# Two transformer blocks on one core: the end of the causal attention moved to DVE, and the experts' tokens turned one expert ahead

## The chip, the cores and the metric

The kernel runs on one NeuronCore of a Trainium2 chip. Its engines work side by side, each through its own list of instructions, and meet only at semaphores: PE (TensorE, matrix products), DVE (VectorE), ACT (ScalarE), POOL (GpSimd), and SP (SyncE), which here only issues transfers between HBM and SBUF. SBUF is the working memory; PE writes its results to eight banks of PSUM, which POOL cannot read. The metric is the device time of one execution, in microseconds, as a median of runs. One further execution was recorded by the hardware profiler.

## The reference

The input is x of 16 batches of 256 tokens by 128 features. Two blocks follow each other, each of the form x + s * silu-gate: s comes from attention, the gate from a feed-forward part.

```python
xn = layernorm(x)
s = windowed_attention(xn, W_qkv, W_out)      # 16 heads of 8, window of 32 keys
g = silu(experts(xn, wg, W1, b1, W2, b2))     # top-1 of 8 experts, 128 -> 512 -> 128, gelu
x = x + s * g
xn = layernorm(x)
q, k, v = split_heads(xn @ Wq.T), split_heads(xn @ Wk.T), split_heads(xn @ Wv.T)
sim = where(causal, q @ k.T / sqrt(8), -max)
e = exp(sim - max(sim))
attn = e / (sum(e) + exp(denom_bias))
s = (attn @ v) @ Wo.T + bo
g = silu(coupled_network(xn))                 # three cycles of a small network on all tokens
x = x + s * g
```

In the experts' part each token goes to the row `slot = expert * capacity + rank` of a buffer, each expert (641 rows at most, padded to 672) is computed on its own rows, and each token's result is gathered back.

## The kernel before, in words

The order of the work is written out by hand, engine by engine: five functions, one for each engine, and every wait in them names a semaphore and a count. No scheduler moves anything. An engine waits at its first unfulfilled wait, whatever stands behind it.

The stages, in order of time: layer norm and routing (to about 30 us in the profile); windowed attention for batches 0 to 7 (`windowed(0, HALF)`), while POOL scatters the tokens to the experts' rows in HBM; the eight experts; windowed attention for batches 8 to 15, while POOL gathers the experts' results back, 128 rows a transfer; the coupled network; the causal attention for 16 batches. The helpers `each` and `each_late` run the middle iterations in a hardware loop and write out the first and last ones; `age` is 0 in the first iterations, `left` is 0 in the last one, `par` is the half of the double buffer.

The experts' stage: SP loads an expert's weights `W1s` and `W2s` (L456, L457, 256 KB each) and its token rows `EB` (L460, 336 KB, from `xin_rows`) once the second product of the expert two before has ended, and stores the result `YB` to `y_rows` (L451). All these lie in the tile BIG, but for YB, which lies in GATES. PE first turns the token rows by six transposes into PSUM bank pair 0 (L933), and DVE copies them to `EBT` (L1552). Then PE makes the first product, eight matrix products of 336 columns (L944); ACT applies gelu to each (L1234). The second product (L952, 24 of them) starts when the last gelu is done; DVE adds the bias (L1557). Each fp32 product shows as two instructions in the trace. The first turn of expert 0 stands behind the last copy of windowed attention's batch 7 by ACT (L1110), which itself follows PE's projection (L717).

The causal attention: for each batch n six units of scores (L856, with the mask L862) go through DVE's maximum (L1494), ACT's exponential (L1172) and DVE's transposition (L1505). The products with the values and the sums for the denominator, `values(n, par, u)` (L879), come in three portions, u = 2, 3 and 4, and stand behind the scores of the same numbers of the next batch. ACT then copies both halves of the result out of PSUM (`keep_sums`: numerators L1186, denominators plus bias L1187), DVE inverts the denominators in three steps (`invert`: L1514, L1518, L1522), POOL multiplies (`scale`, L612), PE projects (`project`, L891), ACT copies the result out (`keep_out`, L1193), and POOL adds `bo`, multiplies by the gate and adds x (`finish`: L617, L621, L627). SP stores the batch (L484). For the last batch, n = 15, nothing else is left to do beside this sequence but the rest of batches 13 and 14.

## Time and profile before

| What | Value |
|---|---|
| median of 3 runs | 608.26 us (608.24 to 608.61) |
| profiled execution, its own time | 609.36 us |
| profiled execution, span from first to last instruction | 607.6 us |
| mean granted PE clock in it | 0.942 of full speed |
| busy over the span | PE 83%, DVE 74%, ACT 66%, POOL 41% |
| shares of the chain that ended last | PE 47%, DVE 25%, issue 10%, POOL 8%, ACT 7%, DMA 1% |

The busy shares are averages over stages that differ: in the experts' stage DVE is almost idle and PE almost full, in the causal attention DVE is almost full. The chain that ended last is followed back from the last instruction through whatever released each step, so a stage is bound by what stands in it there. The profile calls a time in which an engine waited for nothing it can name "issue".

### The profile page before, as it was taken

The page shows a single profiled execution, that of the slowest core. Times are in us where ns is not written, and L with a number is a line of the kernel's source. Part 1 is how long each engine was busy: PE and PEld are TensorE (multiplying, and loading weights), DVE is VectorE, ACT ScalarE, POOL GpSimd, SP SyncE. Part 2 cuts the span into 40 slices and gives each one's busy share as a digit, 9 for nine tenths or more (in the row PEclk, how much of TensorE's full clock was granted, in tenths as well). Part 3 has the DMA queues.
Part 4 walks back from the last instruction along what each step waited for, and adds up shares of the span by engine and source line. Part 5 has one row for each costly group of instructions (what it writes and reads, how often), then busy time and mean ns, then how long its engine had stood idle before and what let it go on. Part 6 is the DMA issues. An engine that isn't in the chain of part 4 may idle for free.

```text
span 607.6 us, 19724 instructions
## 1 busy us (share of the span) xinstructions
PE 504.8 (83%) x8006; PEld 350.6 (58%) x8006; DVE 447.2 (74%) x857; ACT 401.8 (66%) x1157; POOL 248.3 (41%) x258
## 2 busy tenths in 40 slices
PE   3979976889898878676699997798999989999872
PEld 2957765677677667565532223455666656666551
DVE  6699996121112159899898888989999999999970
ACT  1269992323422489676487779688888888887850
POOL 5327720000000068886440000545566666667533
PEclk9999996799999979877699999799999999999987
DMA  9511130024322111110055520000000000000000
GB/s 275 156 50 56 54 103 2 1 81 126 114 81 81 47 46 38 29 33 6 2 120 123 109 64 1 2 3 2 12 11 18 9 9 9 9 11 15 11 11 26
DMA packets 27422, 29.68 MB, mean 49 GB/s; under 512 B 4833, under 2 KB 19170, under 8 KB 27362
## 3 DMA queue, kind: packets, MB, share of 16 engines
q1 hardware_dynamic: 25314, 24.64, 15.3%
q0 software_dynamic: 2048, 4.20, 2.4%
q8 instruction: 43, 0.70, 0.5%
q14 instruction: 17, 0.14, 0.1%
HBM read 12.84 MB, written 9.70 MB: 37 GB/s over the span
## 4 chain that ended last, share of the span: by engine, by line
PE 47%; DVE 25%; issue 10%; POOL 8%; ACT 7%; DMA 1%; DVEq 0%; POOLq 0%; ACTq 0%
PE ps L879 12%; PE ps L952 7%; PE ps L856 7%; DVE MX L1494 5%; DVE BIG L1505 5%; PE ps L944 4%; POOL BIG L526 4%; PE ps L988 3%; ACT BIG L1234 3%; DVE BIG L1445 3%; PE ps L684 2%; DVE MX L1430 2%; DVE XN L1326 2%; PE ps L1006 2%; PE ps L764 2%
## 5 line engine op out<-in xcount | busy, mean ns | idle before, releaser
L1172 ACT ACTIVATE PRS<-ps,MX 128x32 f32<-128x32 f32 (+5 forms) x384 | 103.6, 431 | 17.0 <-DVE MX L1494 16.9
L1494 DVE TENSOR_REDUCE MX<-ps 128x4 f32<-128x512 f32 (+7 forms) x128 | 92.1, 739 | 15.3 <-PE ps L862 15.3
L856 PE MATMUL ps<-kz,qy 64*128 64x384 f32 (+7 forms) x512 | 86.0, 449 | 5.0 <-POOL qy L594 2.7
L526 POOL DMA_INDIRECT BIG<-y_rows,SLOT x32 | 31.0, 968 | 141.7 <-DMA y_rows<-GATES 132.9
L1234 ACT ACTIVATE BIG<-ps,b 128x336 f32<-128x336 f32 x64 | 33.2, 541 | 56.0 <-PE ps L944 54.3
L1557 DVE TENSOR_TENSOR GATES<-ps,b 112x384 f32<-112x384 f32 x16 | 8.9, 558 | 82.9 <-PE ps L952 82.9
L879 PE MATMUL ps<-BIG,Vbd 128*32 128x256 f32 (+7 forms) x1024 | 55.7, 295 | 16.8 <-DVE BIG L1505 16.8
L1505 DVE STREAM_TRANSPOSE BIG<-PRS 128x512 f32<-128x512 f32 (+2 forms) x96 | 61.3, 665 | 0.0
L1172 ACT ACTIVATE XNS<-ps,MX 128x256 f32<-128x256 f32 (+1 forms) x128 | 47.6, 518 | 15.7 <-DVE MX L1494 15.7
L856 PEld LDWEIGHTS ps<-kz,qy 64*128 64x128 f32 x512 | 41.6, 190 | 22.4 <-issue 14.8
L879 PE MATMUL ps<-BIG,cf 128*32 128x256 f32 (+7 forms) x1024 | 52.4, 290 | 0.0
L952 PE MATMUL ps<-BIG 128*112 128x128 f32 x384 | 43.9, 274 | 6.1 <-ACT BIG L1234 6.1
L592 POOL TENSOR_TENSOR kz<-qkT,cf 128x512 f32<-128x512 f32 x16 | 16.7, 1042 | 78.6 <-ACT qkT L1161 78.6
L879 PEld LDWEIGHTS ps<-BIG,Vbd 128*32 128x32 f32 x1024 | 27.0, 110 | 37.5 <-issue 17.3
L952 PEld LDWEIGHTS ps<-BIG 128*112 128x112 f32 x384 | 42.3, 177 | 10.3 <-issue 5.3
L1430 DVE TENSOR_REDUCE MX<-ps 128x16 f32<-128x1024 f32 x32 | 38.1, 1192 | 7.4 <-PE ps L752 7.4
L944 PE MATMUL ps<-BIG 128*128 128x336 f32 x128 | 39.6, 464 | 4.0 <-DVE BIG L1552 2.3
L517 POOL DMA_INDIRECT xin_rows<-XN,SLOT x32 | 31.4, 980 | 25.5 <-DVE SLOT L1401 16.0
L603 POOL TENSOR_TENSOR Vbd<-GATES,cf 128x1024 f32<-128x1024 f32 x16 | 34.6, 2160 | 11.5 <-ACT GATES L1180 11.5
L752 PEld LDWEIGHTS ps<-kz,qy 64*128 64x128 f32 x512 | 36.9, 205 | 2.9 <-ACT qy L1085 1.9
L1445 DVE STREAM_TRANSPOSE BIG<-PRS 128x896 f32<-128x896 f32 (+1 forms) x32 | 36.7, 1148 | 2.2 <-ACT PRS L1105 1.8
L752 PE MATMUL ps<-kz,qy 64*128 64x128 f32 (+1 forms) x512 | 37.0, 289 | 1.4 <-ACT qy L1085 1.4
(160 smaller groups left out, 1133.7 us busy)
## 6 DMA issues: line engine op xcount, KB each, us to landing
BIG<-BIG SPq DMA_DIRECT2D x48, 128.0 KB, 2.3
BIG<-in_L_ffn_W_dram SPq DMA_DIRECT2D x16, 256.0 KB, 3.5
xin_rows<-zeros SPq DMA_DIRECT2D x1, 2688.0 KB
BIG<-xin_rows SPq DMA_DIRECT2D x8, 336.0 KB, 4.8
y_rows<-GATES SPq DMA_DIRECT2D x8, 336.0 KB, 2.9
X<-in_L_attn_x_dram SPq DMA_DIRECT2D x4, 512.0 KB, 6.3
out_dram<-OB SPq DMA_DIRECT2D x16, 128.0 KB, 1.8
b<-in_L_ffn_b_dram SPq DMA_DIRECT2D x1, 512.0 KB, 4.9
```

The lines of the kernel that those rows point to most:

```text
L526: pool.indirect_dma_start(G[:, t, :], None, y_rows, bass.IndirectOffsetOnAxis(SLOT[:, t:t + 1], 0)).then_inc(gathered[c], 16)
L752: last = pe.matmul(both, q, kz[r:r + 64, par, :, k0:k0 + kn], start=False, stop=True, skip_group_check=True, tile_position=(r, 0))
L856: pe.matmul(both, q, kz[r:r + 64, par, :, 0:kn], start=(at == 0), stop=False, skip_group_check=True, tile_position=(r, 0))
L879: last = pe.matmul(psO[32 * g:32 * g + 32, part * S + q0:part * S + S], w, PT1[:, par, g, kb, q0:S], start=first and part == 0, stop=True, ...
L944: pe.matmul(PS[1 + (k % 4) // 2][:, k % 2, 0:C2], W1s[:, par, P * f:P * f + P], EBT[:, par, C2 * h:C2 * h + C2], start=True, stop=True).th ...
L952: t = pe.matmul(PS[3][0:ER, h, D * i:D * i + D], HT[:, f, at:at + ER], W2s[:, par, f, :], start=(f == 0), stop=(f == FC - 1))
L1172: last = act.activation(PR1[slot][:, to:to + kn], PS[slot][:, i, src:src + kn], ACT.Exp, bias=MX1[:, slot, j, i, g:g + 1])
L1234: act.activation(HT[:, f, C2 * h:C2 * h + C2], PS[1 + (k % 4) // 2][:, k % 2, 0:C2], ACT.Gelu, bias=b1[:, ds(FC * e + f, 1)]).then_inc(moe ...
L1430: dve.tensor_reduce(MX[:, u, :], PS[u][:, :, :].rearrange("p g (j k) -> p (g j) k", k=64), AX.X, ALU.max, negate=True).then_inc(A.largest_ ...
L1445: dve.transpose(PT0[:, par, :, 224 * u:224 * u + 224 + 32 * u], PR[:, u, :, 32 - 32 * u:S]).then_inc(A.turned, 1)
L1494: a = dve.tensor_reduce(MX1[:, slot, j, :, :], PS[slot][:, :, at:at + 2 * kn].rearrange("p i (g k) -> p i g k", g=2), AX.X, ALU.max, negat ...
L1505: a = dve.transpose(PT1[:, par, :, 0:j + 1, 32 * j:32 * j + 32], PR1[slot][:, 2 * at:2 * at + 4 * kn].rearrange("p (g k q) -> p g k q", g= ...
```

## The change

It has three parts.

1. The experts. Token rows are turned one expert ahead: the six transposes of expert e + 1 stand on PE between the first and the second product of expert e, those of expert 0 in front of the last projection of windowed batch 7. DVE's copies move with them. On SP, from expert 1 on, the token rows are loaded ahead of the weights.
2. The last batch of the causal attention. The multiplication by the inverse denominators and the three last steps (add `bo`, times gate, plus x) are done by DVE, which reads PE's results directly from the PSUM banks. ACT's two copies for this batch (L1186, and the last L1193) fall away, and so do four instructions of POOL.
3. In the last iteration the portion u = 4 of the values of batch 14 stands behind the last unit of scores instead of in front of it.

```diff
 SP         def expert(e, par, age, left):
             after(sp, moe["down"], 2 * e - 2)
-            sp.dma_start(W1s[:, par, :], ...)
-            sp.dma_start(W2s[:, par, :, :], ...)
             if age == 0:
+                sp.dma_start(W1s[:, par, :], ...)
+                sp.dma_start(W2s[:, par, :, :], ...)
                 sp.wait_ge(scattered, 16 * TILES)
             sp.dma_start(EB[:, par, :, :], ...).then_inc(rows_in[par], 16)
+            if age:
+                sp.dma_start(W1s[:, par, :], ...)
+                sp.dma_start(W2s[:, par, :, :], ...)
 SP         def keep(n, par, age, left):
-            sp.wait_ge(L1.fin_ready, n + 1)
+            if left:
+                sp.wait_ge(L1.fin_ready, n + 1)
+            else:
+                sp.wait_ge(L1.last_steps, 3)
 POOL           if not left:
                     scale(n - 1, 1 - par)
                     finish(n - 2, par)
-                    scale(n, par)
                     finish(n - 1, 1 - par)
-                    finish(n, par)
 PE     windowed:
+                    if not left and not begin:
+                        turn_tokens(0, 0)
                     if not left:
                         project(A, w_out0, n, par)
 PE     causal:
-                        if u in A.KEYS_AT and age:
+                        if u in A.KEYS_AT and age and (left or u < 4):
                             values(n - 1, 1 - par, u)
                     if not left:
+                        values(n - 1, 1 - par, 4)
                         project(n - 2, par)
 PE     def turn_tokens(e, par):
+            pe.wait_ge(rows_in[par], arrived(e, par))
+            after(pe, moe["cols"], 2 * e)
+            ...                                   # the six transposes, as before
 PE     def expert(e, par, age, left):
             ...                                   # the first product
+            if left:
+                turn_tokens(e + 1, 1 - par)
             for h in (0, 1):
                 pe.wait_ge(moe["gelu"], 8 * e + 8)
 ACT                if not left:
                     keep_out(n - 2, par)
-                    keep_sums(n, par)
+                    keep_last_sums(n, par)        # L1187 alone
                     keep_out(n - 1, 1 - par)
-                    keep_out(n, par)
 DVE    def finish_last(n, par):                   # behind the last invert
+            dve.wait_ge(A.inverses_made, n + 1)
+            dve.wait_ge(A.o_ready, n)
+            dve.tensor_tensor(oT[:, par, :], psO[:, 0:S], RD[:, par, :], ALU.mult).then_inc(A.o_ready, 1)
+            c = Chain(dve, A.last_steps)
+            rows = SG[:, par, 0:2, :]
+            dve.wait_ge(A.fin_ready, n - 1)
+            dve.wait_ge(A.out_made, n + 1)
+            c.link(dve.tensor_tensor(rows, psX[:, 0:S]..., bo[:, :]..., ALU.add))
+            c.link(dve.tensor_tensor(rows, rows, XN[:, 2 * n:2 * n + 2, :], ALU.mult))
+            dve.wait_ge(stored[par], 16 * (n // 2))
+            dve.tensor_tensor(OB[:, par, :, :], X[:, 2 * n:2 * n + 2, :], rows, ALU.add).then_inc(A.last_steps, 1)
 DVE    def expert(e, par, age, left):
+            if age == 0 and par == 0:
+                keep_tokens(e, par)               # the two copies L1552
+            if left:
+                keep_tokens(e + 1, 1 - par)
```

The change has a line number for each line of its own, so the same instruction stands under another number in it: L933 becomes L942, L944 becomes L958, L952 becomes L968, L717 becomes L722.

PE from the last windowed batch of the first half into experts 0 and 1, before (L933 the turning, L944 and L952 the first and second product of an expert):

```order
L772 MATMUL ps<-BIG,cf 32x32 x4
L717 MATMUL ps<-w_out,oT 128x128 x2
L933 MATMUL ps<-cf,BIG 128x112 x6
L944 MATMUL ps<-BIG 128x336 x8
L952 MATMUL ps<-BIG 112x128 x24
L933 MATMUL ps<-cf,BIG 128x112 x6
L944 MATMUL ps<-BIG 128x336 x8
L952 MATMUL ps<-BIG 112x128 x24
```

Here an expert's turning, its first and its second product follow each other without mixing. The same place in the change:

```order
L777 MATMUL ps<-BIG,cf 32x32 x4
L942 MATMUL ps<-cf,BIG 128x112 x6
L722 MATMUL ps<-w_out,oT 128x128 x2
L958 MATMUL ps<-BIG 128x336 x8
L942 MATMUL ps<-cf,BIG 128x112 x6
L968 MATMUL ps<-BIG 112x128 x24
L958 MATMUL ps<-BIG 128x336 x8
L942 MATMUL ps<-cf,BIG 128x112 x6
L968 MATMUL ps<-BIG 112x128 x24
```

The turning of expert 0 has moved in front of the projection, and the turning of each later expert in front of the second product of the one before.

SP's transfers for the last two looped and written-out experts, before (L456 and L457 the weights, L460 the token rows, L451 the store of results):

```order
L168 COMPARE_AND_BRANCH
L456 DMA BIG<-in_L_ffn_W_dram 128x512
L457 DMA BIG<-in_L_ffn_W_dram 128x512
L460 DMA BIG<-xin_rows 112x768
L451 DMA y_rows<-GATES 112x768
L456 DMA BIG<-in_L_ffn_W_dram 128x512
L457 DMA BIG<-in_L_ffn_W_dram 128x512
L460 DMA BIG<-xin_rows 112x768
```

Each expert's rows stand behind its own 512 KB of weights. And in the change (L461 the token rows, L464 and L465 the weights, L452 the store):

```order
L169 COMPARE_AND_BRANCH
L461 DMA BIG<-xin_rows 112x768
L464 DMA BIG<-in_L_ffn_W_dram 128x512
L465 DMA BIG<-in_L_ffn_W_dram 128x512
L452 DMA y_rows<-GATES 112x768
L461 DMA BIG<-xin_rows 112x768
L464 DMA BIG<-in_L_ffn_W_dram 128x512
L465 DMA BIG<-in_L_ffn_W_dram 128x512
```

The token rows now follow the store of the expert two before directly, with no weights between.

The end of DVE's list before, the last unit's transposition and the two inversions (L1514, L1518, L1522 of batch 14, then of batch 15):

```order
L1505 STREAM_TRANSPOSE BIG<-PRS 128x4x6x32
L1505 STREAM_TRANSPOSE BIG<-XNS 128x4x5x32
L1514 STREAM_TRANSPOSE DT<-XTS 128x256
L1518 RECIPROCAL RC<-DT 128x32
L1522 STREAM_TRANSPOSE RD<-RC 128x256
L1514 STREAM_TRANSPOSE DT<-XTS 128x256
L1518 RECIPROCAL RC<-DT 128x32
L1522 STREAM_TRANSPOSE RD<-RC 128x256
```

DVE's work ends here, and ACT, POOL and PE finish the batch. And in the change:

```order
L1526 STREAM_TRANSPOSE BIG<-PRS 128x4x6x32
L1526 STREAM_TRANSPOSE BIG<-XNS 128x4x5x32
L1535 STREAM_TRANSPOSE DT<-XTS 128x256
L1539 RECIPROCAL RC<-DT 128x32
L1543 STREAM_TRANSPOSE RD<-RC 128x256
L1535 STREAM_TRANSPOSE DT<-XTS 128x256
L1539 RECIPROCAL RC<-DT 128x32
L1543 STREAM_TRANSPOSE RD<-RC 128x256
L1550 TENSOR_TENSOR oT<-ps,RD 128x256
L1556 TENSOR_TENSOR GATES<-ps,bo 128x256
L1558 TENSOR_TENSOR GATES<-GATES,XN 128x256
L1560 TENSOR_TENSOR OB<-X,GATES 128x256
```

Four instructions have come behind the last inversion, one in place of POOL's L612 and three in place of its last L617, L621 and L627.

## Rows read from the trace of the kernel before

**Rows 1.** chain of waits, one looped expert: start us, us, engine and line.

```profile
154.39 5.50 PE ps L952 x48
...
160.43 0.52 DVE BIG L1552
...
161.06 4.80 PE ps L944 x16
...
166.65 5.49 PE ps L952 x48
```

**Rows 2.** timeline of that expert: start us, us, engine, line; SPq issues transfers.

```profile
159.72 0.74 PE L933 MATMUL ps<-cf,BIG 112*128 112x112 f32 x6
...
160.64 0.35 SPq L451 DMA_DIRECT2D y_rows<-GATES  x1
...
161.27 0.36 SPq L456 DMA_DIRECT2D BIG<-in_L_ffn_W_dram  x1
...
162.35 0.36 SPq L460 DMA_DIRECT2D BIG<-xin_rows  x1
```

**Rows 3.** windows over six expert periods, busy us (instructions) by engine, PE clock.

```profile
129.96:203.01 73.05, 65.05 (x420) 52.88 (x420) 11.71 (x24) 24.98 (x49) 0.00 (x0) 1.00 0.30 89
```

**Rows 4.** timeline from the first half's last projection to expert 0.

```profile
107.69 1.22 PE L717 MATMUL ps<-w_out,oT 128*128 128x128 f32 x4 [1.90 <-DVE oT L1423]
...
109.47 1.38 PE L933 MATMUL ps<-cf,BIG 112*128 112x112 f32 x6 [0.56 <-ACT BIG L1110]
...
110.98 6.19 PE L944 MATMUL ps<-BIG 128*128 128x336 f32 x16
...
112.54 1.28 ACT L1234 ACT_TABLE_LOAD   x1 [3.13 <-PE ps L944]
```

**Rows 5.** windows, same columns, while expert 0 starts.

```profile
111.00:114.00 3.00, 3.00 (x6) 1.88 (x7) 0.40 (x1) 1.44 (x2) 0.00 (x0) 0.52 0.00 0
```

**Rows 6.** transfers issued 158 to 170: tile, count, KB, us to landing.

```profile
y_rows<-GATES SPq DMA_DIRECT2D x1, 336.0 KB, 2.8
BIG<-xin_rows SPq DMA_DIRECT2D x1, 336.0 KB, 5.4
```

**Rows 7.** transfers issued 161.2 to 161.5: first load of weights, 256 KB.

```profile
BIG<-in_L_ffn_W_dram SPq DMA_DIRECT2D x1, 256.0 KB, 3.3
```

**Rows 8.** transfers issued 80 to 92: rows of experts 0 and 1.

```profile
BIG<-xin_rows SPq DMA_DIRECT2D x2, 336.0 KB, 4.1
```

**Rows 9.** windows around the last scores and the last values.

```profile
582.50:588.20 5.70, 2.85 (x74) 2.06 (x66) 5.70 (x8) 3.81 (x12) 1.46 (x2) 1.00 0.08 23
...
588.80:592.00 3.20, 3.20 (x48) 2.09 (x44) 0.56 (x2) 0.00 (x0) 2.17 (x4) 0.54 0.02 5
```

**Rows 10.** timeline of the last batch's end.

```profile
594.14 0.38 ACT L1186 ACTIVATE XTS<-ps 128x256 f32<-128x256 f32 x1 [6.29 <-PE ps L879]
594.42 0.47 ACT L1187 ACTIVATE XTS<-ps,ebias 128x256 f32<-128x256 f32 x1
...
596.32 0.72 POOL L612 TENSOR_TENSOR oT<-XTS,RD 128x256 f32<-128x256 f32 x1 [3.62 <-DVE RD L1522]
...
597.09 0.71 PE L891 MATMUL ps<-w_out,oT 128*128 128x128 f32 x4 [2.38 <-POOL oT L612]
...
601.28 0.72 POOL L627 TENSOR_TENSOR OB<-X,GATES 128x256 f32<-128x256 f32 x1 [0.18 <-POOL GATES L621]
```

**Rows 11.** groups of DVE instructions by form: busy us, mean ns.

```profile
L1423 DVE TENSOR_TENSOR oT<-ps,RD 128x256 f32<-128x256 f32 x16 | 6.2, 389 | 0.1
...
L1389 DVE TENSOR_TENSOR GATES<-GATES 128x256 f32<-128x256 f32 x1 | 0.4, 426 | 0.0
```

**Rows 12.** timeline, two operands from SBUF on DVE beside one on POOL.

```profile
245.12 1.27 POOL L539 TENSOR_TENSOR BIG<-BIG 128x512 f32<-128x512 f32 x1
245.31 1.62 DVE L1338 SCALAR_TENSOR_TENSOR XN<-XN,BIG 128x512 f32<-128x512 f32 x1
...
258.99 0.68 DVE L1338 SCALAR_TENSOR_TENSOR XN<-XN,BIG 128x512 f32<-128x512 f32 x1
```

More of the change, by code:

```diff
@@ L129, in __init__ @@
         self.v_taken = sem(f"{name}_v_taken")
+        self.last_steps = sem(f"{name}_last_steps")
         self.v_ready = sem(f"{name}_v_ready")
@@ L455, in expert @@
                 after(sp, moe["down"], 2 * e - 2)
-                sp.dma_start(W1s[:, par, :], w1_dram[:, ds(e * FF, FF)]).then_inc(experts_in[par], 16)
-                sp.dma_start(W2s[:, par, :, :], w2_dram[:, ds(e * FC, FC), :]).then_inc(experts_in[par], 16)
                 if age == 0:
+                    sp.dma_start(W1s[:, par, :], w1_dram[:, ds(e * FF, FF)]).then_inc(experts_in[par], 16)
+                    sp.dma_start(W2s[:, par, :, :], w2_dram[:, ds(e * FC, FC), :]).then_inc(experts_in[par], 16)
                     sp.wait_ge(scattered, 16 * TILES)
@@ L461, in expert @@
                              ).then_inc(rows_in[par], 16)
+                if age:
+                    sp.dma_start(W1s[:, par, :], w1_dram[:, ds(e * FF, FF)]).then_inc(experts_in[par], 16)
+                    sp.dma_start(W2s[:, par, :, :], w2_dram[:, ds(e * FC, FC), :]).then_inc(experts_in[par], 16)
                 if age:
@@ L923, in causal, with arrived, turn_tokens @@
                     each_late(pe, step)
-            windowed(0, HALF)
-            def expert(e, par, age, left):
-                arrived = 16 * (e // 2 + 1) if isinstance(e, int) else even(e, par) + 16
-                pe.wait_ge(rows_in[par], arrived)
+            def arrived(e, par):
+                return 16 * (e // 2 + 1) if isinstance(e, int) else even(e, par) + 16
+            def turn_tokens(e, par):
+                pe.wait_ge(rows_in[par], arrived(e, par))
                 after(pe, moe["cols"], 2 * e)
@@ L936, in expert @@
                         t.then_inc(moe["turned"], 1)
-                pe.wait_ge(experts_in[par], 2 * arrived)
+            windowed(0, HALF)
+            def expert(e, par, age, left):
+                pe.wait_ge(experts_in[par], 2 * arrived(e, par))
                 for f in range(FC):
@@ L1187, in keep_sums, with keep_last_sums @@
                     act.activation(OS[:, par, S:2 * S], psO[:, S:2 * S], ACT.Identity, bias=ebias[:, 0:1]).then_inc(A.sums_kept, 1)
+                def keep_last_sums(n, par):
+                    act.wait_ge(A.pv_made, n + 1)
+                    act.activation(OS[:, par, S:2 * S], psO[:, S:2 * S], ACT.Identity, bias=ebias[:, 0:1]).then_inc(A.sums_kept, 1)
                 def keep_out(n, par):
@@ L1488, in causal @@
                 A = L1
+                psO, psX = PS[3][:, 0, :], PS[3][:, 1, :]
                 def largest(n, par, u):
@@ L1523, in invert, with finish_last @@
                                       .broadcast_to([P, JB * HG, HD])).then_inc(A.inverses_made, 1)
+                def finish_last(n, par):
+                    dve.wait_ge(A.inverses_made, n + 1)
[5 more added lines that the diff above has]
+                    dve.wait_ge(A.out_made, n + 1)
+                    c.link(dve.tensor_tensor(rows, psX[:, 0:S].rearrange("p (t d) -> p t d", d=D),
+                                             bo[:, :].unsqueeze(1).broadcast_to([P, 2, D]), ALU.add))
+                    c.link(dve.tensor_tensor(rows, rows, XN[:, 2 * n:2 * n + 2, :], ALU.mult))
+                    dve.wait_ge(stored[par], 16 * (n // 2))
+                    dve.tensor_tensor(OB[:, par, :, :], X[:, 2 * n:2 * n + 2, :], rows, ALU.add).then_inc(A.last_steps, 1)
                 def step(n, par, age, left):
@@ L1540, in step @@
                             invert(n, par, part)
+                        finish_last(n, par)
                 each_late(dve, step)
@@ L1545, in _, with keep_tokens @@
             windowed(0, HALF)
-            def expert(e, par, age, left):
+            def keep_tokens(e, par):
                 for h in (0, 1):
@@ L1552, in expert @@
                     dve.tensor_copy(EBT[:, par, C2 * h:C2 * h + C2], PS[0][:, h, 0:C2]).then_inc(moe["cols"], 1)
+            def expert(e, par, age, left):
+                if age == 0 and par == 0:
+                    keep_tokens(e, par)
+                if left:
+                    keep_tokens(e + 1, 1 - par)
                 after(dve, y_stored[par], 16 * (e // 2) if isinstance(e, int) else even(e, par))
```

## The prediction

> **What bounds the kernel now.** I read the chain of waits first, over the whole span and then stage by stage, because the busy shares mix stages with different limits. In the experts' stage the chain is on PE: second product, turning, first product, second product, with one copy of DVE and the last gelu between them [rows 1]. The windows say the same: over six expert periods PE is busy 65.05 of 73.05 us at full clock, and DVE 11.71, ACT 24.98 [rows 3]. One period is 73.05 / 6 = 12.18 us. So what leaves PE's path here shortens the kernel one for one, as the stage behind starts from the last expert's store. The second place is the end of the last batch, where five engines hand one piece of work to each other and nothing lies beside it [rows 10]. The third place, the last scores, I read in the windows: DVE is busy all 5.70 of 5.70 us there [rows 9].
>
> All sums are against the profiled execution's own 609.36 us (span 607.6 and 1.8 around it); it is 1.10 above the median of 608.26, and I carry the difference over at the end.
>
> **The experts, if the rows are there in time.** In the looped expert the second product ends at 154.39 + 5.50 = 159.89 (call this moment E). Then the turning's tail, DVE's copy (0.52) and its hand-over keep PE from the first product until 161.06, 1.17 us after E. The first product takes 4.80, to 165.86; the last gelu is done 0.67 later and the second product starts at 166.65 [rows 1]. In the change the turning stands in that last gap of 166.65 - 165.86 = 0.79, in which PE waited for ACT. It takes 0.74 [rows 2]: it fits. DVE's copies then lie beside the second product. So each of the seven steps from one expert to the next loses what stands between E and the first product, 1.17 less some 0.04 of ordinary issue: 1.13. Seven times 1.13 is 7.9 us. The second product would start 5.59 behind E (4.80 + 0.79).
>
> **Expert 0.** Its turning goes from 109.47 to before the projection at 107.69, where PE waits for DVE anyway; it takes 1.38 at half clock. The first product may then start at 109.47, when ACT's copy is done, instead of 110.98: 1.51 us. The rows of expert 0 were issued before 92 and needed 4.1 us, so they are there [rows 8]. What decides the second product of expert 0 is ACT: it loads its gelu table when the first result arrives (112.54, 1.28 us) and then does eight gelus, so it moves with the first product [rows 4]. The bounds: PE is near half clock there, 0.52 from 111 to 114 [rows 5]. If the clock rises no earlier than now, more of the first product runs slow, PE ends up behind ACT, and only about 0.7 stays. If it rises earlier, because PE has no pause in front, the projection (1.22 at half, 0.71 at full clock in [rows 10]) and the first result gain too, about 2.6 in all. I take 1.5.
>
> **Are the rows there in time?** This is the step with the least certainty. For experts 2 to 7 the token rows are needed at E + 4.80, and they cannot be asked for before the second product at E has ended. SP issues the store at 160.64 = E + 0.75 and its next transfer at 161.27 = E + 1.38 [rows 2]. The store lands 2.8 us after issue [rows 6], at E + 3.55. The next in line, now the weights with 256 KB, lands 3.3 after issue [rows 7], at E + 4.68, which is 1.13 for 256 KB. The rows have 336 KB, so 1.13 x 336 / 256 = 1.48 behind the store: E + 5.03. With the spread of the transfers, up to about E + 5.5. So PE would wait 0.2 to 0.7 beyond E + 4.80, then turn (0.74) and start the second product at E + 5.8 to 6.3 instead of 5.59. I take E + 6.04, 0.45 late, six times: 2.7 us given back. The ends: nothing, if the rows land by E + 4.8, and the case of the rival below. The weights now come last, but are not needed until the next expert, E + 11, and land where the rows land now, at 162.35 + 5.4 = E + 7.9 [rows 2, 6]. So the stage gives 7.9 - 2.7 = 5.2, and with expert 0 6.7 us.
>
> **The last batch.** Before: values end, ACT copies both halves from 594.14 to 594.89, the inversion on DVE and its hand-over take 1.43 to 596.32, POOL multiplies, PE projects from 597.09 for 0.71, and POOL, which first finishes batch 14, ends at 601.28 + 0.72 = 602.00 [rows 10]. After: ACT copies only the denominators, 594.14 + 0.47; the inversion takes 1.43, to 596.04; DVE multiplies from PSUM, 0.39 as L1423 of the same shape does, to 596.43; a hand-over of 0.05 and the projection of 0.71 bring 597.19; then three DVE steps at 0.43 (L1389, both operands in SBUF, same shape [rows 11]) with some 0.05 of waits, 598.53. Saved: 602.00 - 598.53 = 3.47; I take 3.5. SP has stored batch 14 by then: POOL's part for it starts when ACT's copy is done and ends some 2.5 us later, near 597.7. The bounds are 2.7, if one DVE step waits for a whole POOL step of 0.72, and 5.2, if the clock below is kind.
>
> Here a port can speak against the change. The trace shows it: DVE's step L1338 with two operands from SBUF takes 0.68 alone, but 1.62 when it starts 0.19 behind a POOL instruction of 1.27, as if it had stood until POOL was done [rows 12]. The Trainium skill says so as well ("SBUF — State Buffer", section "Who interferes with whom"): such a DVE instruction and a GpSimd instruction that reads SBUF exclude each other, and the second one stands still. The trace agrees, with the 1.62. Two of the three last DVE steps have both operands in SBUF, and POOL's last step for batch 14 ends near 597.7, when the first of these comes up at 597.66. By the row as by the rule that costs 0.0 to 0.7; I keep it in the bound.
>
> **The last scores.** Moving the portion of values behind the last scores lets PE end those scores about 1.5 us earlier. DVE, which takes them up, has no gap in that stretch [rows 9], so its last transposition, for which the last values wait, comes no earlier. The portion itself is needed by ACT only after the last exponential. I take 0; the bounds are -0.3 and +0.3.
>
> **The clock.** In the last values PE is granted 0.54 of full speed from 588.8 to 592 [rows 9], some 3.2 us that would otherwise have taken 1.7. The end of the kernel moves forward by about 7 us, and so the low stretches may fall elsewhere, here and in windowed attention: I give this plus or minus 1.5 and no mean.
>
> **The sum.** 609.36 - 1.5 - 7.9 + 2.7 - 3.5 + 0 = 599.2. Against the median: 608.26 - 10.2 = 598.1 us.
>
> **Rivals.**
> - Rows in time: the transfers behind a store run faster than I reckon, or start earlier, and nothing of the 7.9 is lost. 608.26 - 12.9 = 595.4. For it: the lateness is only a few tenths of a microsecond. Against it: even E + 5.03 is late. Chance 0.2.
> - Rows as late behind their issue as now: 5.4 us [rows 6], because the weights issued behind them share the engines. They land at E + 1.38 + 5.4 = E + 6.78, the second product starts 2.0 later than 5.59, six times 12.0, and the sum is -1.5 - 7.9 + 12.0 - 3.5 = -0.9: 607.4, almost no change. Against it: the first weights, in the same place, needed 3.3. Chance 0.05.
> - Slower: the three transfers are served as one and end together at E + 7.9, where the last of them ends now. PE then stands in front of a finished gelu until E + 8.6, 3.0 late, six times 18, and the time is 608.26 - 12.9 + 18 = 613.4. The point from which the change is slower: rows later than E + 7.0, as 12.9 / 6 = 2.15 beyond E + 4.85. Against it: the transfers now land one after the other, 2.8, 3.3 and 5.4 behind their issues. Chance 0.04.
> - The clock or the port takes most of the gain at the ends: expert 0 at 0.7, the last batch at 2.7, PE slow for one more stretch of the last values and of windowed attention (1.7 each), rows at E + 5.5: 608.26 - 0.7 - 7.9 + 4.2 - 2.7 + 3.4 = 604.6. Chance 0.13.
>
> My forecast has the remaining 0.58, with a range of its own of 596 to 601. The range for 8 in 10 takes in most of the first rival and part of the last: 594.3 to 602.8. A change of under 0.2% (1.2 us) can't be told from none. Faster: my case, the first rival and the last, and part of the second, 0.93; same 0.03; slower 0.04.
>
> **What would show it.** The period of an expert in the chain: 11.5 with the rows somewhat late, 11.1 in time, over 12.2 if I am wrong about the transfers. The idle time of PE before the turning, released by a transfer, gives the lateness directly; before the first product there should be none, and DVE's copies should have no one waiting for them. Expert 0's first product should start within 0.1 of the end of ACT's copy. In the end of the last batch, DVE's last step should be over 4.4 us after the last values, against 7.9 now. The last transposition of DVE should come as long after the last but one scores as before. The prediction is wrong if the rows land later than E + 6, or if the stages behind the experts do not move forward with them.

## The result, and the profile after

| | before | changed |
|---|---|---|
| median of the first runs | 608.25 us (4 runs, 606.68 to 608.61) | 597.33 us (4 runs, 597.07 to 601.85) |
| ratio, with its 95% interval | | 0.984 (0.9804 to 0.9877) |
| profiled execution, own time / span | 609.36 / 607.6 us | 597.33 / 595.5 us |
| once more, beside the experiments | 608.80 us (11 runs, 606.21 to 612.58) | 600.57 us (6 runs, 598.66 to 604.88), ratio 0.9877 (0.984 to 0.9913) |

The change makes the kernel faster, by 8.2 to 10.9 us. The forecast was 598.1 (range 594.3 to 602.8), so both medians lie in the range. But its terms were not all right, and errors of both signs cancelled. Each ratio is an estimate of its own, and can differ by up to 0.002 from the quotient of the two medians.

The page of the changed kernel, its part on the chain that ended last (shares of the span, by engine and by line):

```profile
PE 43%; DVE 27%; issue 9%; POOL 7%; ACT 6%; DMA 6%; SPq 1%; DVEq 0%; ACTq 0%; POOLq 0%
PE ps L886 12%; PE ps L968 7%; PE ps L863 7%; DVE MX L1515 5%; DVE BIG L1526 5%; DMA BIG<-xin_rows 4%; POOL BIG L533 4%; PE ps L1004 3%; DVE BIG L1465 2%; DVE MX L1450 2%; PE ps L689 2%; DVE XN L1346 2%; PE ps L1022 2%; PE ps L1018 2%; DVE PRS L1457 2%
```

A line stands here that was not there before: the transfer of the token rows, `DMA BIG<-xin_rows`, with 4% of the span. The chain of waits shows how it got there, in one looped expert (start us, us, what):

```profile
131.66 0.57 DVE GATES L1601
...
132.39 0.37 SPq L452
...
133.04 4.14 DMA BIG<-xin_rows
...
137.30 0.79 PE ps L942 x6
138.09 5.26 PE ps L968 x48
...
144.89 4.19 DMA BIG<-xin_rows
...
149.21 0.79 PE ps L942 x6
150.00 5.26 PE ps L968 x48
```

Between two second products (L968) of the chain there is no first product and no gelu any more, as in [rows 1], but the store's issue, the transfer of the rows and the turning (L942). The timeline of the same expert (start us, us, engine, line, what; in brackets PE's idle time and what ended it):

```profile
131.46 4.69 PE L958 MATMUL ps<-BIG 128*128 128x336 f32 x16
...
132.39 0.37 SPq L452 DMA_DIRECT2D y_rows<-GATES  x1
...
133.04 0.34 SPq L461 DMA_DIRECT2D BIG<-xin_rows  x1
...
137.30 0.79 PE L942 MATMUL ps<-cf,BIG 112*128 112x112 f32 x6 [1.16 <-DMA BIG<-xin_rows]
```

PE ended the first product at 136.15 and stood until the rows landed at 137.18. Nothing stands in front of the first product: DVE's copy is gone from there.

The timeline of the last batch's end, which answers to [rows 10]:

```profile
586.39 0.47 ACT L1208 ACTIVATE XTS<-ps,ebias 128x256 f32<-128x256 f32 x1 [6.30 <-PE ps L886]
586.89 0.45 DVE L1535 STREAM_TRANSPOSE DT<-XTS 128x256 f32<-128x256 f32 x1 [5.26 <-ACT XTS L1208]
...
588.24 0.42 DVE L1550 TENSOR_TENSOR oT<-ps,RD 128x256 f32<-128x256 f32 x1
...
588.72 0.71 PE L898 MATMUL ps<-w_out,oT 128*128 128x128 f32 x4 [1.77 <-DVE oT L1550]
589.25 0.72 POOL L634 TENSOR_TENSOR OB<-X,GATES 128x256 f32<-128x256 f32 x1 [0.18 <-POOL GATES L628]
589.54 0.42 DVE L1556 TENSOR_TENSOR GATES<-ps,bo 128x256 f32<-128x256 f32 x1 [0.87 <-PE ps L898]
590.00 0.43 DVE L1558 TENSOR_TENSOR GATES<-GATES,XN 128x256 f32<-128x256 f32 x1
590.46 0.42 DVE L1560 TENSOR_TENSOR OB<-X,GATES 128x256 f32<-128x256 f32 x1
```

The last values end at 586.36, DVE's last step at 590.88: 4.52 us, against 594.12 to 602.00, 7.88 us, before. Laid end to end, the two traces differ like this (us):

| stretch | before | changed | less by |
|---|---|---|---|
| start to expert 0's first product | 110.98 | 108.19 | 2.79 |
| expert 0's first product to its second | 6.90 | 6.07 | 0.83 |
| second product of expert 0 to that of expert 7 | 85.13 | 81.60 | 3.53 |
| from there to the last values | 385.24 | 384.63 | 0.61 |
| last values | 5.87 | 5.87 | 0 |
| last values to the last compute instruction | 7.88 | 4.52 | 3.36 |
| from there to the end of the span | 5.6 | 4.6 | 1.0 |
| sum | 607.6 | 595.5 | 12.1 |

### The profile page after: what moved, and what is told of

Its sections match the earlier page's. It is cut to its first block, busy times and chain, and to the rows that moved or that the text cites. A ratio compares the mean times of both kernels' runs of the same rounds, so it can differ in the third digit from the quotient of the medians.

```text
span 595.5 us, 19724 instructions
## 1 busy us (share of the span) xinstructions
PE 493.8 (83%) x8006; PEld 342.4 (57%) x8006; DVE 449.7 (76%) x861; ACT 400.3 (67%) x1155; POOL 245.8 (41%) x254
## 4 chain that ended last, share of the span: by engine, by line
PE 43%; DVE 27%; issue 9%; POOL 7%; ACT 6%; DMA 6%; SPq 1%; DVEq 0%; ACTq 0%; POOLq 0%
PE ps L886 12%; PE ps L968 7%; PE ps L863 7%; DVE MX L1515 5%; DVE BIG L1526 5%; DMA BIG<-xin_rows 4%; POOL BIG L533 4%; PE ps L1004 3%; DVE BIG L1465 2%; DVE MX L1450 2%; PE ps L689 2%; DVE XN L1346 2%; PE ps L1022 2%; PE ps L1018 2%; DVE PRS L1457 2%
## 5 line engine op out<-in xcount | busy, mean ns | idle before, releaser
L863 PEld LDWEIGHTS ps<-kz,qy 64*128 64x128 f32 x512 | 41.3, 189 | 23.1 <-issue 14.7
L968 PE MATMUL ps<-BIG 128*112 128x128 f32 x384 | 43.4, 273 | 0.9 <-ACT BIG L1254 0.7
L968 PEld LDWEIGHTS ps<-BIG 128*112 128x112 f32 x384 | 42.4, 177 | 1.6 <-ACT BIG L1254 1.6
L1119 ACT ACTIVATE PRS<-ps,MX 128x32 f32<-128x32 f32 (+1 forms) x128 | 28.1, 306 | 19.3 <-DVE PRS L1457 18.9
L958 PE MATMUL ps<-BIG 128*128 128x336 f32 x128 | 37.9, 448 | 0.9 <-ACT BIG L1126 0.6
L1590 DVE COPY BIG<-ps 128x336 f32<-128x336 f32 x16 | 7.4, 502 | 40.9 <-PE ps L942 40.9
```

The costliest lines, as they stand in the source:

```text
L863: pe.matmul(both, q, kz[r:r + 64, par, :, 0:kn], start=(at == 0), stop=False, skip_group_check=True, tile_position=(r, 0))
L958: pe.matmul(PS[1 + (k % 4) // 2][:, k % 2, 0:C2], W1s[:, par, P * f:P * f + P], EBT[:, par, C2 * h:C2 * h + C2], start=True, stop=True).th ...
L968: t = pe.matmul(PS[3][0:ER, h, D * i:D * i + D], HT[:, f, at:at + ER], W2s[:, par, f, :], start=(f == 0), stop=(f == FC - 1))
```

## Experiments

All are timed beside runs of the kernel before on the same chip; the last one was run only once. The periods are read from the chain of waits, from one second product to the next (seven of them, the last without a turning).

| kernel | median us | ratio to before (95%) | six periods, mean | last |
|---|---|---|---|---|
| changed (second time) | 600.57 | 0.9877 (0.984 to 0.9913) | 11.92 | 10.48 |
| end of the last batch alone | 605.03 | 0.9945 (0.9922 to 0.9968) | 12.18 | 12.08 |
| experts' part alone | 605.25 | 0.9935 (0.9907 to 0.9963) | 12.18 | 10.48 |
| weights ahead of rows | 618.91 | 1.0173 (1.0139 to 1.0207) | 14.78 | 10.48 |
| expert 0 turned late | 602.51 | 0.9881 (0.9845 to 0.9916) | 12.27 | 10.48 |
| portion of values in its old place | 601.11 | 0.9866 (0.983 to 0.9902) | 11.92 | 10.48 |
| rows a whole expert ahead | 593.72 | 0.9756 (0.9725 to 0.9786) | 10.79 | 10.73 |
| weights issued when the rows have landed | 594.75 | 0.9777 (0.9748 to 0.9806) | 11.21 | 10.48 |
| rows ahead of the store, first time | 593.55 | 0.9766 (0.9731 to 0.9802) | 10.79 | 10.73 |
| rows ahead of the store, second time | 593.91 | 0.9762 (0.9729 to 0.9796) | 10.79 | 10.73 |
| rows ahead of the store, gelu table loaded early | 593.98 | 0.975 (0.9719 to 0.9781) | 10.79 | 10.74 |
| POOL kept busy at the end | 604.68 (one run) | | 11.95 | 10.48 |

**The two large parts, each alone.** For the end of the last batch the kernel before gets `finish_last`, `keep_last_sums` and SP's new wait, as in the diff of the change; for the experts' part it gets `turn_tokens`, `keep_tokens` and SP's new order.

> The kernel before with the last batch's end alone changed (DVE scales and sums from the banks). Theory: the parts add up, and this one is worth what its steps are shorter, 7.88 us behind the last values becoming 4.52, so 3.4 us, about 604.9. Rival: the end of the program also gets shorter by the 1.0 us by which it did in the changed kernel (5.6 us from the last compute instruction to the end of the span before, 4.6 after), because POOL is no longer the last engine at work: 603.9, with 4.6 to 4.8 in the profile.

> The kernel before with the experts' part alone changed (turning one expert ahead, rows loaded ahead of weights). Theory: seven steps from expert to expert take 81.6 us in place of 85.1, and expert 0 starts 1.5 us earlier, with up to 2 us more from PE's clock: 601.2 to 603.3. Rival: PE's clock around expert 0 gave the changed kernel most of what it gained there by chance of that profile, and then the window of the first product of expert 0 is granted half speed here too, and the time is above 603.3.

The end alone takes 605.03, 3.5 us less than the 608.51 beside it; in its trace 4.5 us lie between the last values and DVE's last step, as in the changed kernel, and 4.6 from there to the end, so the 1.0 us belongs to this part. By the medians alone the two theories, 604.9 and 603.9, can't be told apart. The experts' part alone takes 605.25, 3.3 us less, which is a smaller gain than the theory had. The reason is in the periods: 12.4, 12.2, 12.1, 12.3, 11.8 and 12.2 us, in the mean no shorter than the 12.18 of [rows 3]. The rows landed 4.7 us behind their issue in this trace (4.3 in that of the changed kernel):

```profile
BIG<-xin_rows SPq DMA_DIRECT2D x6, 336.0 KB, 4.7
```

So when the rows are as late as that, turning ahead is worth nothing but in front of expert 0's second product (2.7 us earlier) and in the last of the seven steps (1.6). The time is the rival's, above 603.3, but not its cause, the clock: PE's mean granted clock from 100.5 to 114 is 0.87 here, as in the changed kernel.

Together the two parts alone take off 3.5 + 3.3 = 6.8 us, and the product of their ratios is 0.988. That is the 0.9877 of the changed kernel's second timing, and less gain than the 10.9 us of the first: the parts add up to the smaller of the two measured gains.

**The order of the transfers.** Two kernels move only SP's list. One has the order of before, the other loads the rows of the next expert together with the weights of this one:

```diff
 weights ahead of rows                       rows a whole expert ahead
 after(sp, moe["down"], 2 * e - 2)           after(sp, moe["down"], 2 * e - 2)
+W1s, W2s of e                               +W1s, W2s of e
-if age: (behind the rows)                   +after(sp, moe["turned"], 2 * e)
 EB of e                                     +EB of e + 1
                                             -EB of e
```

> The changed kernel with SP's order of before: weights ahead of the token rows. Theory (transfers are served in the order of their issue): the rows land 7.9 us after the end of the second product, the turning ends at 8.7, a period is 5.5 + 8.7 = 14.2 us in place of 11.85, and the kernel takes 597.3 + 6 x 2.35 = 611.4, slower than before. Rival (the three transfers share the engines, so the order hardly matters): under 2 us slower than the changed kernel, below 599.3.

> The changed kernel, but SP loads the token rows of expert e + 1 together with the weights of expert e, behind the turning of expert e - 1, so a whole expert before PE needs them. Theory (the transfer sets the period): the wait of PE in front of the turning goes, the six periods fall from 11.85 to 11.05 us, 4.8 us in all: 592.5. Rival (the 1.0 us by which the second product starts late comes from the turning itself, 0.79 us on PE, and its hand-overs, which don't fit beside the last gelu): the periods stay at 11.6 or more and the time at 596 to 597.3.

Both went with the theory of the transfer, though neither time was hit. With the weights first the kernel is slower than before, 618.91, by more than the theory's 611.4; its chain of waits:

```profile
134.96 5.26 DMA BIG<-xin_rows
...
140.34 0.79 PE ps L939 x6
141.13 6.92 PE ps L965 x48
...
150.69 4.55 DMA BIG<-xin_rows
...
155.37 1.38 PE ps L939 x6
```

The rows hold PE up until 140.3 and 155.4, 7.9 and 7.3 us behind the end of the second product, and there is a second price that no theory had: the second product takes 6.92 in place of 5.26 and the turning 1.38 in place of 0.79. PE is granted half speed after this pause, as the windows show (busy us by engine, then PE's clock):

```profile
141.80:145.00 3.20, 3.20 (x17) 3.20 (x17) 0.10 (x1) 0.00 (x0) 0.00 (x0) 0.50 0.03 5
```

With the rows a whole expert ahead the time is 593.72. No transfer is left in the chain:

```profile
137.84 5.49 PE ps L971 x48
...
143.32 4.54 PE ps L961 x16
...
147.98 0.55 ACT BIG L1257
...
148.65 5.49 PE ps L971 x48
```

One period is 10.81 us, second product, first product and last gelu. So the six turnings with late rows cost the changed kernel 11.85 - 10.81 = 1.04 us each, 6.2 in all, and this is the gain that it leaves unused.

**What makes the rows late.** Two more kernels take away one neighbour of the transfer each. In the first SP waits for the rows before it issues the weights; in the second it issues the rows of e + 1 at the end of the second product of e - 1, and the store behind it:

```diff
 weights issued when the rows have landed    rows ahead of the store
 EB of e                                     W1s, W2s of e
+wait rows_in[par], this expert's count      +after(sp, moe["down"], 2 * e)
 W1s, W2s of e                               +EB of e + 1
 store of e - 1                               store of e - 1
```

> The changed kernel, but SP issues an expert's weights only when its token rows have landed, so that these have the transfer engines to themselves behind the store. Theory (the weights issued behind them hold the rows up: 336 KB in front of a store took 3.2 us, behind a store and ahead of weights 4.1 to 4.8): the rows land 3.7 us or less behind their issue, the periods fall from 11.9 to about 11.3 us, and the time by 3.5 us to 594 to 597. Rival (the rows need 4.3 us behind a store whatever follows them, because the store itself holds them up): periods and time as in the changed kernel, 597 to 601.

> The changed kernel, but SP loads the rows of expert e + 1 at once when the second product of e - 1 ends, ahead of the store of e - 1, which waits for DVE. Theory (a transfer starts when it is issued and the one in front delays it): the rows are issued about 1.2 us earlier and have no store in front, land 3.3 to 3.6 us behind the issue, at 3.6 us after the end of the second product, in time for the turning at 4.8; the periods fall to 10.8 us as with rows loaded a whole expert ahead, and the time to 593 to 594. Rival (this transfer needs 4.2 us or more wherever it stands): periods of 10.8 to 11.1 too, but the wait in front of the turning stays visible, up to 0.3 us.

The transfers in the changed kernel and in these two, issued from 118 to 190 (tile, count, KB, median us from issue to landing):

```profile
BIG<-xin_rows SPq DMA_DIRECT2D x6, 336.0 KB, 4.3
```

```profile
y_rows<-GATES SPq DMA_DIRECT2D x7, 336.0 KB, 2.8
BIG<-xin_rows SPq DMA_DIRECT2D x6, 336.0 KB, 3.6
```

```profile
y_rows<-GATES SPq DMA_DIRECT2D x7, 336.0 KB, 3.5
BIG<-xin_rows SPq DMA_DIRECT2D x6, 336.0 KB, 3.2
```

With nothing behind them the rows land in 3.6 us instead of 4.3 (all six within 3.5 to 3.8, against 4.1 to 4.8), and five of the six periods become 11.2 to 11.4: the weights issued 0.5 us behind the rows do hold them up, by 0.7 us. With the rows first they need 3.2 us, start 1.3 us earlier, and no wait is left. The store then needs 3.5 us (3.9 when run again) in place of 2.8 to 2.9, and the chain of waits has no wait for it. Expected was 3.3 to 3.6, and 593 to 594; measured 593.55, and 593.91 when run again. This also settles the rival, that the turning itself was the cost: PE turns in all these kernels, and where the rows are in time the period is 10.8. What was expected of the weights issued late (594 to 597) holds with 594.75.

**PE's clock around expert 0.** Undone is only the place of expert 0's turning, which goes back behind ACT's last copy:

```diff
-    if not left and not begin:
-        turn_tokens(0, 0)
 pe.wait_ge(L0.out_taken, HALF)
+turn_tokens(0, 0)
 each(pe, 0, EXPERTS, expert)
```

> The changed kernel, but expert 0 is turned where it was before, behind ACT's last copy. Theory of the clock: without the six transposes in front of the projection PE idles there, its low stretch lasts to the middle of expert 0's first product (13.7 us in both kernels with the old order, 3.4 to 6.8 us in those with the new one), and the time is 2.5 to 3.5 us above the changed kernel. Rival (the clock is chance and only the moved work counts): 1.5 us above it.

The windows of one stretch in the kernel before, in the changed one (both executions) and in this one (busy us by engine, then PE's clock, share of the transfer engines, GB/s):

```profile
100.50:114.00 13.50, 10.21 (x108) 7.41 (x109) 3.34 (x8) 2.21 (x4) 0.00 (x0) 0.50 0.00 1
```

```profile
100.50:114.00 13.50, 11.07 (x124) 7.76 (x124) 3.56 (x9) 5.61 (x11) 0.00 (x0) 0.87 0.01 2
```

```profile
100.50:114.00 13.50, 11.23 (x118) 7.96 (x119) 3.27 (x8) 4.75 (x10) 0.00 (x0) 0.75 0.01 1
```

```profile
100.50:114.00 13.50, 9.05 (x106) 6.71 (x107) 4.49 (x9) 1.07 (x3) 0.00 (x0) 0.54 0.01 1
```

The mean granted clock is 0.50 and 0.54 with the late turning (and 0.53 in the kernel with the end alone changed), and 0.66 to 0.87 in all eleven traces with the early turning. But this window begins at 100.5, and the early turning stands only at about 105. In five of the eleven, the first trace of the changed kernel among them, PE is still at full clock for the projection of batch 6 (at 99.8 to 102.3), before anything in its list has moved. That part can't be the work of the turning. A sharper measure is the pair of the last two projections (L722), with PE at half clock at the first in both kernels. In the changed kernel's second execution:

```profile
101.32 1.22 PE L722 MATMUL ps<-w_out,oT 128*128 128x128 f32 x4 [3.73 <-DVE oT L1443]
105.83 1.38 PE L942 MATMUL ps<-cf,BIG 112*128 112x112 f32 x6
107.80 0.71 PE L722 MATMUL ps<-w_out,oT 128*128 128x128 f32 x4 [0.59 <-DVE oT L1443]
```

And with expert 0 turned late:

```profile
102.36 1.22 PE L722 MATMUL ps<-w_out,oT 128*128 128x128 f32 x4 [3.73 <-DVE oT L1442]
108.84 1.22 PE L722 MATMUL ps<-w_out,oT 128*128 128x128 f32 x4 [1.90 <-DVE oT L1442]
110.62 1.38 PE L940 MATMUL ps<-cf,BIG 112*128 112x112 f32 x6 [0.56 <-ACT BIG L1125]
```

The projections stand 6.48 us apart in both, but behind the turning the last one takes 0.71 in place of 1.22. So it is in all eleven traces with the early turning, against 1.22 in all three without: the clock that rises earlier goes with the turning, and is no chance of one profile. From the last projection to expert 0's second product it is 7.35 us here against 10.31: of the 2.96 us between them 1.51 are the turning that moved, 0.51 the projection at full clock, and 0.94 the first product (6.08 to the second one, against 7.02). So in this pair of traces the clock is worth 1.45 us. In one of the eleven, that with the rows a whole expert ahead, the clock falls again inside the first product, which then takes 6.48.

The times can't confirm it. By the medians, 602.51 against 600.57, the late turning costs 1.9 us, which is between what the theory (2.5 to 3.5) and the rival (1.5) expected; by the ratios, 0.9881 against 0.9877, it costs next to nothing, and the intervals overlap. The trace with the late turning is of the slowest of its six runs, 606.61. In it the first rows land 5.2 us behind their issue, PE stands still for 2.07 us, and the second product behind that pause takes 6.92 us, as in the kernel with the weights first. That the clock gains is shown in the traces; what it is worth in the total is not.

**The last scores.** In the changed kernel the portion of values goes back:

```diff
-                        if u in A.KEYS_AT and age and (left or u < 4):
+                        if u in A.KEYS_AT and age:
-                        values(n - 1, 1 - par, 4)
```

> The changed kernel with the third portion of values of batch 14 in its old place, in front of the last scores. Theory: DVE is full there, so nothing moves, and the time is the changed kernel's within 0.3 us; the start of the last values comes 3.6 us behind the end of the last but one maximum as before. Rival: the portion in front delays the last maximum, and the time is 0.8 us or more above.

The time is 601.11 against 600.57, with the intervals on top of each other: no difference, as expected. The traces bear out the forecast's reason. From the start of the last scores to the last values it is 4.45 us before, 6.00 in the changed kernel and 4.45 with the portion back, so PE does have them 1.55 us earlier. But DVE takes them up no earlier: its last maximum starts 3.43 to 3.44 us in front of the last values in all three.

**The port and the end of the program.** Four multiplications are put on POOL behind its finish of batch 14:

```diff
                     finish(n - 1, 1 - par)
+                    for a, b in ((0, 0), (0, S), (1, 0), (1, S)):
+                        alone(pool)
+                        pool.tensor_tensor(qkT[:, a, b:b + S], kz[:, 0, 0, :], kz[:, 0, 1, :], ALU.mult)
```

> The changed kernel with four more POOL multiplications of 128 x 256 (both inputs and the output in SBUF, on data that nothing reads any more) behind its finish of batch 14, so that POOL works through the end of the last batch. Two things are asked. The port: if a DVE instruction with two operands from SBUF and a POOL instruction exclude each other, the two last DVE steps (L1558, L1560), 0.43 us in the changed kernel, take up to 0.7 us more each, and its first one (L1556, one operand from SBUF) does not; the rival: all stay at 0.43. The end of the program: if POOL being the last engine at work is what makes it 0.9 us longer (5.6 us from the last compute instruction to the end of the span before, 4.6 in the changed kernel), it is longer again here, behind POOL's last multiplication; the rival: 4.6 us behind DVE's last step as now.

The timeline of its end (DVE L1559, L1561 and L1563 are the three last steps, L1556, L1558 and L1560 in the changed kernel):

```profile
593.80 0.42 DVE L1559 TENSOR_TENSOR GATES<-ps,bo 128x256 f32<-128x256 f32 x1 [0.87 <-PE ps L901]
594.19 3.13 POOL L661 TENSOR_TENSOR qkT<-kz 128x256 f32<-128x256 f32 x4
...
594.26 0.93 DVE L1561 TENSOR_TENSOR GATES<-GATES,XN 128x256 f32<-128x256 f32 x1
595.22 0.83 DVE L1563 TENSOR_TENSOR OB<-X,GATES 128x256 f32<-128x256 f32 x1
```

The step with one operand from SBUF takes 0.42 as ever. The two with both operands from SBUF take 0.93 and 0.83, against 0.43 and 0.42 in the changed kernel, while POOL's instructions run. So a DVE instruction of that form takes 0.4 to 0.5 us longer here beside one of POOL, as if it stood still behind it. The Trainium skill has this as the rule of the shared port ("SBUF — State Buffer", section "Who interferes with whom"), and the trace agrees, with the one-operand step as the control. In the changed kernel POOL ended at 589.97 and L1558 began at 590.00 and took 0.43, so it cost nothing.

POOL's last multiplication ends at 597.32 and the span at 602.8, 5.5 us later, as in the kernel before (5.6) and in that with the experts' part alone (5.5); in the traces where DVE is last it is 4.6 to 4.7. Here DVE's last step ended at 596.05 already, so the end goes by POOL's last instruction and not by DVE's. So a program that ends on POOL ends 0.8 to 1.0 us later behind its last compute instruction here. Only one run tried it, and why it is so stays open.

**The best version.** On the rows ahead of the store, ACT's gelu table is loaded while ACT waits for PE:

```diff
+                    if not left and not begin:
+                        act.activation(g2[0:32, 0:1], const["sign"][0:32, :], ACT.Gelu)
```

> The kernel with the rows ahead of the store, and ACT's gelu table loaded by a one-column gelu in front of its last copy of windowed attention, while ACT waits for PE. Theory: expert 0's eight gelus start 1.3 us earlier, the second product of expert 0 is then bound by PE's first product (5.6 us behind its start in place of 6.1), and the kernel gains 0.5 us: 593.0. Rival (the table load is hidden or comes back in another place, a further load before the first Exp of windowed attention): no gain or up to 1.3 us slower.

> The kernel with the rows ahead of the store once more, to stand beside the one with the table loaded early on one chip. Both theories: 593.5 with periods of 10.8 us.

ACT loads five tables in all, with the edit as without it, so no load came in elsewhere. The load of the gelu table leaves the path, as a timeline shows:

```profile
102.97 1.28 ACT L1160 ACT_TABLE_LOAD   x1
...
108.97 4.79 PE L961 MATMUL ps<-BIG 128*128 128x336 f32 x16 [0.56 <-ACT BIG L1129]
109.93 2.80 ACT L1259 ACTIVATE BIG<-ps,b 128x336 f32<-128x336 f32 x5 [1.01 <-PE ps L961]
...
114.51 3.75 PE L971 MATMUL ps<-BIG 128*112 128x128 f32 x32 [0.17 <-ACT BIG L1259]
```

From the first product's start to the second product it is 5.54 us, 0.53 less than the 6.07 before it, just what was expected. In the time nothing of it can be seen: 593.98 beside 593.91, ratios 0.975 and 0.9762 with intervals on top of each other. The mechanism is shown, the gain isn't. Expected were 593.0 and 593.5; both came out 0.4 to 1.0 us above. So the best is the order rows, store, weights, 593.55 and 593.91, about 15 us or 2.4% below the kernel before. The runs can't tell it apart from the same with the early table, nor from the kernel with the rows a whole expert ahead (593.72).

A second run of the changed kernel itself stands at the head of the table:

> The changed kernel as it is, to stand beside the others on one chip. Both theories: near 597.3, with the six expert periods at 11.6 to 12.3 us, as far as the rows' transfer varies (landing 4.2 to 4.8 us behind its issue in the traces so far).

Its periods are 11.5 to 12.3, but its time is 600.57, not near 597.3. Where a part of such differences comes from is told under the last heading.

## Why the prediction was right, and where not

- **Bound by PE in the experts' stage, one for one: right only while the rows are in time.** What was taken from the periods came through to the end: the stage behind differs by 0.6 us in the two traces. But in the changed kernel PE itself is not the bound of six of the seven steps; the transfer of the rows is.
- **The first product directly behind the second: right, and a little better than reckoned.** The seven steps with rows in time give 85.13 - 75.45 = 9.7 us (rows a whole expert ahead) where the forecast had 7.9. The step of 5.59 between E and the second product was taken from the looped expert before and is 5.3, because the first product no longer waits and begins 0.15 to 0.2 us before the second product's end in the timeline.
- **How late the rows are: the step that was mis-sized.** The forecast let them land at E + 5.03, 3.65 behind their issue, and took 0.45 us of lateness, 2.7 in all. They landed at E + 5.4 to 5.8 (issued at E + 1.0 to 1.5, and 4.1 to 4.8 more), and the six periods are 1.04 us each, 6.2 in all, longer than with rows in time. The 3.65 us that it reckoned is what the rows take with no weights behind them, 3.6; with the weights behind them it is 4.3. The term left this hold-up of 0.7 us out. Yet the row that it was scaled from, 3.3 us for the first weights, had 256 and 336 KB issued behind it too, so why the scaling from 256 to 336 KB came out too low stays open. Together with the better step this makes 3.5 us for the seven steps instead of 5.2, and in another trace of the same list, that of the experts' part alone, only 1.6. There the mean period of 12.18 is at the mark that the forecast had set for being wrong about the transfers. Its other mark, rows later than E + 6, is passed now and then: in the traces with the experts' part alone, with POOL kept busy and with the late turning the first rows of the six land at E + 6.1, 6.3 and 6.5. The forecast's rival with rows at E + 7.9 describes the kernel with the weights first, and is real there; its point of decision, rows later than E + 7.0, lies between these two sides, and nothing here places it more closely.
- **Expert 0: right in its mechanism, too small in size.** Reckoned 1.5, with 2.6 as the upper end if the clock rose earlier. The two profiles differ by 3.6 there, but 0.8 of it is that the last projection began earlier, and this was luck: in this trace the clock was still full at batch 6's projection, before anything had moved. In the second execution of the changed kernel it was not, and the last projection begins at 107.80, against 107.69 before. What the change gave is 1.5 from the turning and 1.3 from the projection at full speed and the first product, 2.8 in all, just above the upper end that it named. The clock case was named as a bound and not taken, and all eleven traces with the early turning show it.
- **The last batch: right.** 3.5 reckoned, 3.36 measured, each of the four DVE steps at 0.42 or 0.43 in its place. POOL ended 0.03 before the first step that it could have held up, as reckoned.
- **The end of the program: missed.** 0.9 to 1.0 us come from POOL not being last. The forecast let the 5.6 us behind the last compute instruction stand.
- **The last scores: right,** nothing, and for the reason given.
- **Range and rivals.** The terms as measured are 2.8 + 3.5 + 3.4 + 1.0, together 10.7, against 10.2; 0.8 and 0.6 by chance make it 12.1 between the two profiles. Errors of +1.3 and +1.0 stood beside one of -1.7. That the total fell near the forecast is partly this cancelling, and that the first median fell within 1 us of it is luck too: timed again, the gain was 8.2, which is 2.0 under the forecast.

## What to carry to other kernels

When a step is moved forward, look at the transfer that feeds it before counting the gain: here PE was ready about 1 us before its rows in six of eight experts, and the order of the transfers in one queue decided between 593.6, 600.6 and 618.9 us. Issue first what is waited for first, and price a transfer with those behind it in the queue, not only with those in front. In a pure hand-over chain at the end of a program, let the engine that can read the banks do the steps one after another, and see that no instruction of POOL runs beside those of its steps that have both operands in SBUF; fill a pause of PE with whatever transposes are at hand, as they may keep its clock up.

## What the runs showed of the hardware that was not expected

- A transfer is held up by transfers issued behind it: 336 KB behind a store land in 4.1 to 4.8 us with 512 KB of weights issued behind them from 0.5 us on (3.9 to 5.2 over the six traces with this order), in 3.5 to 3.8 us without.
- Six transposes, up to 1.4 us at half speed, in a pause of PE of 1.9 us, go with an earlier rise of PE's clock: the projection behind them takes 0.71 us in eleven traces, against 1.22 in the three without them there.
- The program's end behind the last compute instruction is 5.5 to 5.6 us where POOL is last (three traces) and 4.6 to 4.7 where DVE is (eleven).
- The same program differs by several microseconds from run to run (597.07 to 604.88 for the changed kernel). Part of this goes with where the clock falls in the coupled network, where PE is the bound. The windows of one stretch of it, in the changed kernel and in the one with the portion of values put back (busy us, then the clock):

```profile
305.00:340.00 35.00, 34.26 (x102) 9.85 (x100) 31.17 (x64) 26.43 (x49) 1.78 (x3) 1.00 0.46 98
```

```profile
305.00:340.00 35.00, 33.81 (x94) 9.89 (x94) 29.30 (x70) 23.24 (x46) 2.19 (x4) 0.90 0.48 104
```

From the second product of expert 7 to the last values it is 384.6 us in the first and 387.8 in the second. Of 14 traces, six have PE at half speed for some microseconds between 305 and 340 us, and they need 386.6 to 388.0 us; the others need 384.6 to 386.3. So a difference of 2 to 3 us between two single profiles need not come from the edit. Why the clock falls there in some runs stays open: the kernels with and without it have the same instructions in that stage.
